# Routing rows of a decoder layer stacked in bf16, masked maxima in a tile of their own, and a new order of steps with 90 unread products

**Profiler page.** The page is one execution under the profiler, slowest core; times in us unless marked ns, Lnnn a source line. Parts: engine busy times, 40 slices in busy tenths (PEclk is TensorE's granted clock), DMA queues, the critical chain, the costliest instruction groups (busy, mean ns, idle before and its releaser), DMA issues. The chain is left out here.

```text
span 354.9 us, 7999 instructions
## 1 busy us (share of the span) xinstructions
PE 330.6 (93%) x2835; PEld 242.5 (68%) x2835; DVE 250.1 (70%) x839; ACT 191.6 (54%) x387; POOL 132.1 (37%) x214
## 2 busy tenths in 40 slices
PE   6789989999999999999999999999989999998993
PEld 6789866688756784876576958775655676643572
DVE  2842585248998735699998347899964868898636
ACT  4923835541358758342756874316789627456420
POOL 4382462325611432343554224432226635212301
PEclk9699999999999999999999999999999999899956
DMA  7945880376951016856620165763501063200001
GB/s 269 369 162 175 246 217 5 100 208 179 235 161 36 14 35 173 229 170 144 166 86 17 28 171 163 210 155 85 134 7 37 2 166 111 85 6 0 3 0 59
DMA packets 26360, 42.77 MB, mean 121 GB/s; under 512 B 7469, under 2 KB 18361, under 8 KB 24017
## 3 DMA queue, kind: packets, MB, share of 16 engines
q1 hardware_dynamic: 26009, 41.72, 42.0%
q10 hardware_dynamic: 312, 0.55, 0.4%
HBM read 29.48 MB, written 12.32 MB: 118 GB/s over the span
## 5 line engine op out<-in xcount | busy, mean ns | idle before, releaser
L752 ACT ACTIVATE pa<-bank_a 128x512 f32<-128x512 f32 x64 | 35.9, 601 | 15.0 <-PE bank_a L1206 13.4
L981 DVE CUSTOM_DVE_ANT_0 x<-bank_b,mraw 128x128 bf16<-128x128 f32 x192 | 42.2, 284 | 1.0 <-PE bank_b L1264 0.8
L890 DVE TENSOR_REDUCE nma<-bank_a 128x4 f32<-128x512 f32 x64 | 40.5, 681 | 1.6 <-PE bank_a L1189 1.2
L1095 PE MATMUL bank_a<-xH,wH 128*128 128x256 f32 x128 | 36.9, 289 | 0.6 <-DVE xL L871 0.6
L1096 PE MATMUL bank_a<-xL,wH 128*128 128x256 f32 x128 | 36.0, 281 | 0.0
L1097 PE MATMUL bank_a<-xH,wL 128*128 128x256 f32 x128 | 35.9, 281 | 0.0
L758 ACT ACTIVATE pb<-bank_b 128x512 f32<-128x512 f32 x54 | 30.0, 603 | 6.6 <-PE bank_b L1275 3.7
L881 DVE SCALAR_TENSOR_TENSOR qr<-bank_a,bqk,qkp 128x256 f32<-128x256 f32 x32 | 14.0, 478 | 24.7 <-ACT qkp L723 24.7
L628 POOL TENSOR_TENSOR qkp<-qr,qkp 128x512 bf16<-128x512 f32 x16 | 18.6, 1166 | 32.1 <-DVE qkp L886 32.1
L723 ACT ACTIVATE qkp<-bank_a,bqk 128x256 bf16<-128x256 f32 x32 | 13.4, 471 | 29.9 <-PE bank_a L1097 27.1
L743 ACT ACTIVATE bank_b<-mT 128x512 f32<-128x512 f32 x48 | 27.8, 608 | 2.4 <-DVE x2T L1051 1.1
(11 more groups left out here) (216 smaller groups left out, 825.3 us busy)
## 6 DMA issues: line engine op xcount, KB each, us to landing
scr_q<-qkp SPq DMA_DIRECT2D x8, 384.0 KB, 3.3
qs<-scr_q SPq DMA_DIRECT2D x8, 384.0 KB, 4.4
scr_k<-qkp SPq DMA_DIRECT2D x8, 384.0 KB, 2.9
ks<-scr_k SPq DMA_DIRECT2D x8, 384.0 KB, 4.7
scr_x<-xp SPq DMA_DIRECT2D x8, 384.0 KB, 2.7
qx<-scr_x SPq DMA_DIRECT2D x8, 384.0 KB, 4.0
wraw<-in_L_attn_attn_qkvw_dram SPq DMA_DIRECT2D x2, 1024.0 KB, 8.9
qs<-scr_q SPq DMA_DIRECT2D x8, 256.0 KB, 4.8
```

The source lines that it names most:

```text
L752: act.activation(pa[:, n % NP, :], pa_bank(i, *step)[:], ACT.Exp, scale=HD ** -0.5).then_inc(*ra.is_empty(i, *step))
L890: dve.tensor_reduce(nma[:, b, 4 * j:4 * j + 4], pa_bank(i, *step)[:].rearrange("p (m t) -> p m t", m=KT), AX.X, ALU.max, negate=True).then ...
L981: last = dve.tensor_tensor_reduce(unread[:, part * P:(part + 1) * P], pb_bank(i, *step)[:, r * P:(r + 1) * P], mraw[:], -1.0, -LOWEST, ALU ...
L1095: pe.matmul(dst, lh, rh, start=kt == 0, stop=False)
```

**Old kernel.**

| what | value |
|---|---|
| time, median of 3 runs | 356.28 us (354.99 to 358.32) |
| span of the profiled execution | 354.9 us |
| TensorE busy | 330.6 us (93%), 2835 products |
| TensorE weight loads busy | 242.5 us (68%) |
| VectorE busy | 250.1 us (70%) |
| ScalarE busy | 191.6 us (54%) |
| GpSimd busy | 132.1 us (37%) |
| DMA | 42.77 MB, mean 121 GB/s |

**Reference program.**

```python
def attn(x):                                   # 32 heads of 16
    q, k, v = split(x @ qkvw + qkvb)
    return (softmax(q @ k.T / sqrt(16)) @ v) @ ow + ob
def xattn(x):                                  # 8 groups of 4 heads
    return softmax(x_heads @ ctx.T / sqrt(16) + mask) @ ctx
def ffn(x):
    routing = softmax(x @ gate_w.T)            # 8 experts
    return (x * (routing @ in_channel_scale)) @ sign(weight).T \
           * (routing @ out_channel_scale) + bias
x = layernorm(x + attn(x))
x = layernorm(x + xattn(x))
x = layernorm(x + ffn(x))
```

**Modification.** The change does these things.

- ORDER is a new sequence of the same steps, with two set-up steps more (cs and csd), and UNREAD holds 90 unread products in place of 150.
- The exponentials of the routing (el, 8 values for each token) are split into three bf16 parts, laid as six blocks of 8 columns at a pitch of 16, by four operations on GpSimd (on VectorE in the last group). The input and output scales of the experts are split and stacked in six row blocks in the same way, once. Transposing and both scale products then work in bf16 on 96 rows.
- The bf16 output of the masked maxima, which nobody reads, goes to a tile of its own instead of x2, and their wait on the stores of x2 goes. rc gets memory of its own instead of sharing that of xr, and VectorE's waits for that sharing go.

```diff
--- before.py
+++ after.py
@@ -28,6 +28,8 @@
 HT = P // HD
 E = 8
 NPART = 3
+PITCH = 16
+RR = 6 * PITCH
 SR = 6 * HD
 SM = SR + NPART
...
 ORDER = steps("""
-    C0.w:0 A0.xt:0 A0.xt:1 C0.small A0.lc C0.vs B0.cp:0 C0.w:1 C0.w:2 C0.w:3 C0.w:4 A0.q:0 A0.q:1 A0.v:1 A0.ldq:0
-    A0.q:2 A0.q:3 A0.ldk:0 A0.ldk:1 A0.ldq:1 A0.v:0 A1.xt:0 A1.xt:1 B0.ctx:0 C0.ow C0.mask A1.q:0 A1.q:1 A0.s:0,0
...
+    C0.w:0 B0.cp:0 B0.cp:1 C0.w:1 C0.w:2 A0.lc C0.w:3 C0.w:4 A0.xt:0 C0.small C0.vs C0.sign C0.cs C0.ow A0.xt:1
+    A0.q:0 B0.ctx:0 A0.q:1 A0.ldq:0 A0.v:1 A0.q:2 A0.q:3 A0.v:0 A1.xt:0 A0.ldk:0 A0.ldk:1 A0.ldq:1 A1.xt:1 A1.q:0
...
-UNREAD = {('A', 1, 'q', 0): 1, ('A', 0, 's', 0, 0): 7, ('A', 0, 's', 0, 2): 1, ('A', 0, 's', 0, 7): 2,
-          ('A', 0, 'mt', 0): 6, ('B', 0, 'xt', 0): 4, ('A', 1, 'q', 2): 1, ('A', 1, 'q', 3): 1,
-          ('B', 0, 's', 0, 0): 5, ('B', 0, 'mt', 0): 9, ('A', 1, 's', 0, 6): 2, ('A', 1, 'mt', 0): 1,
-          ('B', 0, 'st', 0, 2): 1, ('B', 0, 'pv', 0, 0): 1, ('B', 0, 'ot', 0, 0): 1, ('B', 1, 'xt', 0): 1,
-          ('B', 0, 'is', 1): 3, ('B', 1, 'st', 0, 0): 7, ('A', 2, 'ct', 1): 1, ('B', 1, 'is', 1): 3,
-          ('B', 2, 'st', 0, 0): 1, ('B', 2, 'pv', 0, 0): 5, ('A', 3, 's', 1, 3): 2, ('A', 3, 's', 1, 7): 2,
-          ('B', 2, 's', 1, 0): 2, ('B', 2, 'st', 0, 7): 1, ('B', 2, 'rr', 0): 2, ('A', 3, 'ct', 1): 1,
-          ('B', 3, 'ctx', 1): 2, ('B', 3, 'xt', 1): 5, ('B', 2, 'rl', 1): 3, ('B', 2, 'rt', 1): 2,
-          ('B', 2, 'rr', 1): 2, ('B', 3, 's', 0, 1): 2, ('B', 3, 's', 0, 6): 1, ('B', 3, 's', 0, 7): 2,
-          ('B', 3, 's', 1, 0): 9, ('B', 3, 'mt', 0): 3, ('B', 3, 's', 1, 6): 3, ('B', 3, 's', 1, 7): 2,
-          ('B', 3, 'st', 0, 0): 6, ('B', 3, 'st', 0, 2): 4, ('B', 3, 'st', 0, 3): 1, ('B', 3, 'st', 0, 4): 1,
-          ('B', 3, 'ot', 0, 0): 4, ('B', 3, 'ot', 0, 1): 4, ('B', 3, 'st', 1, 5): 3, ('B', 3, 'pv', 1, 1): 2,
-          ('B', 3, 'ot', 1, 1): 1, ('B', 3, 'rl', 0): 2, ('B', 3, 'rt', 0): 4, ('B', 3, 'rr', 0): 2,
-          ('B', 3, 'cx', 1, 0): 3, ('B', 3, 'rt', 1): 1, ('B', 3, 'is', 1, 0): 2}
+UNREAD = {('A', 1, 'xt', 1): 1, ('A', 0, 's', 0, 0): 9, ('A', 0, 'st', 1, 0): 1, ('B', 0, 'xt', 0): 4,
+          ('B', 0, 's', 0, 3): 1, ('B', 0, 'cx', 1): 3, ('B', 1, 'rl', 0): 3, ('A', 2, 'mt', 1): 1,
+          ('B', 1, 'pv', 1, 1): 1, ('A', 2, 'ot', 1, 1): 2, ('B', 2, 'st', 0, 2): 2, ('B', 2, 'st', 0, 3): 1,
+          ('B', 2, 's', 1, 0): 3, ('A', 3, 'ct', 1): 3, ('B', 3, 'xt', 1): 3, ('B', 2, 'rl', 1): 2,
+          ('B', 3, 's', 0, 3): 3, ('B', 2, 'rr', 1): 5, ('B', 2, 'os', 1): 2, ('B', 3, 's', 1, 0): 7,
+          ('B', 3, 'mt', 0): 6, ('B', 3, 'st', 0, 0): 7, ('B', 3, 'pv', 0, 1): 1, ('B', 3, 'ot', 0, 1): 4,
+          ('B', 3, 'pv', 1, 1): 2, ('B', 3, 'cx', 1, 0): 9, ('B', 3, 'rr', 1): 4}
...
-        icf = sb("icf", [E, H], F32)
-        ocf = sb("ocf", [E, H], F32)
+        cs6 = sb("cs6", [RR, 2, H], BF16)
...
+        masked = sb("masked", [P, 8 * P], BF16)
...
-        rT = sb("rT", [E, TOK], F32)
+        es = sb("es_parts", [P, GB, 6, PITCH], BF16)
+        er = sb("er", [P, GB, E], F32)
+        rT = sb("rT", [RR, TOK], BF16)
...
-        rc = at("rc", [P, P], F32, xr)
+        rc = sb("rc", [P, P], F32)
...
+                elif thread == "C" and name == "csd":
+
+                    sp.wait_ge(cs_split, 4)
+                    for k, c in enumerate((0, 1, 2, 0, 1, 0)):
+                        sp.dma_start(cs6[k * PITCH:k * PITCH + E], cs_parts[:, c]).then_inc(cs_stacked, 16)
...
+            def split_routes(i, b):
+
+                rb.wait_emptied(pool, i, "rt", b)
+                if i == 0:
+                    pool.wait_ge(ld_zeros, 1)
+                pool.tensor_copy(es[:, b, 0:3, 0:E], el[:, b, :].rearrange("p (o e) -> p o e", o=1).broadcast_to([P, 3, E])).then_inc(route_split[b], 1)
+                pool.wait_ge(route_split[b], 4 * i + 1)
+                pool.tensor_tensor(er[:, b, :], el[:, b, :], es[:, b, 0, 0:E], ALU.subtract).then_inc(route_split[b], 1)
+                pool.wait_ge(route_split[b], 4 * i + 2)
+                pool.tensor_copy(es[:, b, 3:5, 0:E], er[:, b, :].rearrange("p (o e) -> p o e", o=1).broadcast_to([P, 2, E])).then_inc(route_split[b], 1)
+                pool.wait_ge(route_split[b], 4 * i + 3)
+                pool.tensor_tensor(es[:, b, 5, 0:E], er[:, b, :], es[:, b, 3, 0:E], ALU.subtract).then_inc(route_split[b], 1)
...
+                elif thread == "B" and name == "rt" and i < LAST:
+                    split_routes(i, step[1])
+                elif thread == "C" and name == "cs":
+                    pool.wait_ge(ld_cs, 32)
+                    pool.tensor_copy(cs_parts[:, 0], cs_raw[:]).then_inc(cs_split, 1)
+                    pool.wait_ge(cs_split, 1)
+                    pool.tensor_tensor(cs_rest[:], cs_raw[:], cs_parts[:, 0], ALU.subtract).then_inc(cs_split, 1)
+                    pool.wait_ge(cs_split, 2)
+                    pool.tensor_copy(cs_parts[:, 1], cs_rest[:]).then_inc(cs_split, 1)
+                    pool.wait_ge(cs_split, 3)
+                    pool.tensor_tensor(cs_parts[:, 2], cs_rest[:], cs_parts[:, 1], ALU.subtract).then_inc(cs_split, 1)
                 elif thread == "B" and name == "is" and i < NG - 1:
...
-                    act.activation(rT[:, tokens(step[1])], pb_bank(i, *step)[0:E, 0:P], ACT.Copy).then_inc(*rb.is_empty(i, *step))
+                    act.activation(rT[:, tokens(step[1])], pb_bank(i, *step)[0:RR, 0:P // 2].bitcast(BF16), ACT.Copy).then_inc(*rb.is_empty(i, *step))
...
-                    for k in range(GB):
-                        if earlier("ctx", k, place):
-                            dve.wait_ge(c_third[k], earlier("ctx", k, place))
...
-                    unread = x2[:, b, :].bitcast(BF16)
                     if g > 1:
                         rb.wait_emptied(dve, i, "s", b, g - 2)
-                    if i > 0:
-
-                        dve.wait_ge(out_stored[b], 16 * i)
+                    elif b > 0 or i > 0:
+                        rb.wait_emptied(dve, *((i, "s", 0) if b > 0 else (i - 1, "s", 1)), HT - 2 + g)
                     for r in range(4):
                         col = (4 * (g % 2) + r) * KT + g // 2
                         part = 4 * (g % 2) + r
-                        last = dve.tensor_tensor_reduce(unread[:, part * P:(part + 1) * P], pb_bank(i, *step)[:, r * P:(r + 1) * P], mraw[:], -1.0, -LOWEST,
+                        last = dve.tensor_tensor_reduce(masked[:, part * P:(part + 1) * P], pb_bank(i, *step)[:, r * P:(r + 1) * P], mraw[:], -1.0, -LOWEST,
                                                         ALU.add, ALU.min, nmb[:, b, col:col + 1])
                     last.then_inc(*rb.is_empty(i, *step))
                 elif thread == "B" and name == "ot":
...
+                    if i == LAST:
+                        dve.tensor_copy(es[:, b, 0:3, 0:E], el[:, b, :].rearrange("p (o e) -> p o e", o=1).broadcast_to([P, 3, E])).then_inc(route_split[b], 1)
+                        dve.wait_ge(route_split[b], 4 * i + 1)
+                        dve.tensor_tensor(er[:, b, :], el[:, b, :], es[:, b, 0, 0:E], ALU.subtract).then_inc(route_split[b], 1)
+                        dve.wait_ge(route_split[b], 4 * i + 2)
+                        dve.tensor_copy(es[:, b, 3:5, 0:E], er[:, b, :].rearrange("p (o e) -> p o e", o=1).broadcast_to([P, 2, E])).then_inc(route_split[b], 1)
+                        dve.wait_ge(route_split[b], 4 * i + 3)
+                        dve.tensor_tensor(es[:, b, 5, 0:E], er[:, b, :], es[:, b, 3, 0:E], ALU.subtract).then_inc(route_split[b], 1)
...
                 elif thread == "B" and name == "rr":
                     b = step[1]
-                    rb.wait_emptied(pe, i, "rt", b)
-                    pe.transpose(dst[0:E, 0:P], el[:, b, :], idf[:]).then_inc(*rb.is_full(i, *step))
+                    pe.wait_ge(route_split[b], 4 * i + 4)
+                    pe.transpose(dst[0:RR, 0:P // 2].bitcast(BF16), es[:, b].rearrange("p c e -> p (c e)"), idb[:]).then_inc(*rb.is_full(i, *step))
                 elif thread == "B" and name == "is":
                     b = step[1]
                     rb.wait_emptied(pe, i, "rr", b)
                     if i == 0 and b == 0:
-                        pe.wait_ge(ld_cs, 32)
+                        pe.wait_ge(cs_stacked, 96)
                     for k, kt in enumerate(tiles_of(i, step)):
-                        last = pe.matmul(dst[:, k * P:(k + 1) * P], icf[:, kt * P:(kt + 1) * P], rT[:, tokens(b)], start=k == 0, stop=True,
+                        last = pe.matmul(dst[:, k * P:(k + 1) * P], cs6[:, 0, kt * P:(kt + 1) * P], rT[:, tokens(b)], start=k == 0, stop=True,
                                          skip_group_check=True)
                     last.then_inc(*rb.is_full(i, *step))
                 elif thread == "B" and name == "os":
-                    pe.matmul(dst[:], rT[:, tokens(step[1])], ocf[:], start=True, stop=True).then_inc(*rb.is_full(i, *step))
```

(77 more changed lines are left out.)

70 lines of the change are left out of this document (17 added, 53 removed).

**Estimate beforehand.** TensorE was taken to bound the kernel, VectorE next. Savings of about 20, 4 and 4 us summed to 28 us of TensorE work; half, 13 to 14 us, was taken, so 356.3 becomes 343 us, range 333 to 356.

**Effect.** Change in run time: +4.3%.

The changed kernel takes 371.56 us (median of 4 runs, 370.57 to 372.56) against 356.03 us for the kernel before beside it: a ratio of 1.043, 95% interval 1.0387 to 1.0473. It is 15.5 us slower; I had forecast 13 us faster. Executions of one kernel differ by 1 to 3%, so every ratio and interval here compares the faster executions of the two kernels in one session, and need not be the quotient of the medians.

The account below looks back on a forecast made before the run.

Parts of the forecast that it names:

- set-up copies off TensorE: Copies in the set-up, listed among the added work as not on TensorE; no time was given for them.
- TensorE bounds the kernel, so work taken off it shortens the run: From 71 to 284 us TensorE is busy 33.5 to 35.3 of 35 or 36 us; removing 28 us shortens the run.
- halving: Of 28 us saved on TensorE, half, 13 to 14 us, was taken, for gaps, VectorE's small slack and tail waits.
- The unread products: 150 become 90; 60 fewer at 0.34 us each save about 20 us, some 33 of them between 71 and 284 us.
- in-scale groups: Input-scale products of the experts go from fp32 on 8 rows to bf16 on 96, saving about 4 us.
- out-scale groups: Output-scale products of the experts fall from 0.6 to 0.34 us each; 16 of them save 4 us.
- The operations ahead of the routing transpose: Four small operations per sequence on GpSimd, VectorE in the last group, counted as added work without a time.
- The other side that was named: a lower clock: Gaps the products filled lower the clock; 20 us of work at half speed costs 20 us, about 363; slower 0.09.

**Why the prediction was wrong.**

**The main cause.** The time was lost in the set-up, which the forecast did not look at. With the first steps in their old sequence and the split of the expert scales in a stretch where GpSimd has nothing to do, and all the rest as changed, the kernel took 359.97 us instead of 371.56: 11.6 of the 15.5 us by these medians, some 10 by the ratios to the kernel before (1.0146 instead of 1.043). What is left, a ratio of 1.0146 with an interval of 1.003 to 1.026, lies in the stage after the start, 73.2 us instead of 66.6, less some 4 us that the end gains.

**The new first steps were put at nothing.** That is the step that failed. The forecast named "set-up copies off TensorE" without a price and had no term at all for the new sequence of the first steps. Such steps are off TensorE but on the engines that feed it. In the new sequence ScalarE waits until 22.7 us for the feed-forward weight, then spends 6.3 us on signs and the output weight, and takes the first queries at 28.8 us instead of 19.3; VectorE casts the first tokens at 17.4 us instead of 7.7, and TensorE waits 12.0 us for it instead of 3.1; and the first sequence's self-attention maxima end at 63.2 us instead of 50.2. The two delays run side by side: with only the weights moved back the kernel took 370.50 us, with only the tokens moved back 371.77. With the whole old start it took 367.38, because the split of the expert scales, 6.5 us on GpSimd over 8 partitions, now stood ahead of the context and the maxima; moving this too gave 359.97.

**"TensorE bounds the kernel, so work taken off it shortens the run": the work went, the time did not.** This step failed too, and it carried the gain. TensorE's busy time fell by 21.9 us. In the long stage from group 1's to the last group's exponentials it fell from 195.7 to 180.6 us at the same mean clock of 0.99, and the stage took 203.3 us instead of 202.3: all of the work that went there came back as idle time. The kernel before without 53 of its 150 unread products took 358.11 us, a ratio of 1.006 (0.9975 to 1.0145), so leaving out such products alone gives nothing either. I had allowed for gaps by halving; for the unread products of that stage, nothing would have been right. Why they give nothing is only partly shown: in the one profile of that kernel, its slowest run, TensorE's groups of unread products took 14.5 us less, yet its whole busy time fell by 1.5 us only, with the granted clock at 0.93 and 0.95 in two windows where it had been 1.00.

**The sizes of the work.** The unread products were sized about right: 0.34 us each, 20 us for 60, and their groups' busy time fell from 46.3 to 26.2 us. Four in a row in the chain of the kernel before take 0.93 us, 0.23 each, so the larger figure holds the ends of short rows of products and stretches at half clock. The scale products saved more than forecast: the in-scale groups fell from 10.3 to 3.2 us (forecast 4 saved), the out-scale groups from 9.6 to 3.1 (forecast 4 saved). The forecast kept the number of rows, and it halved: 64 to 32 and 16 to 8, as the trace has two rows for an fp32 product of the scales and one for a bf16 product. These three come to 33.7 us, the forecast's to 28, and TensorE's whole busy time fell by 21.9 only: groups overlap in time, and the products that stayed became slower, the 256 products of the self-attention scores with a mean of 233 ns instead of 220. None of these sizes is what failed.

**The operations ahead of the routing transpose.** The forecast added them without a price. In the old sequence, where the transpose follows at once, TensorE waited 9.6 us for them, and the kernel with the parts of the change alone and the split of the expert scales out of the way took 365.47 us (ratio 1.023, interval 0.998 to 1.047, so not settled by the ratio). In the changed kernel TensorE waits for them about 1 us. This is what the new sequence does well.

**The other side that was named: a lower clock.** The forecast had it that gaps which the products filled would lower the clock, and that this would cost time. The first half is borne out: the mean granted clock fell from 0.966 to 0.938, in the first third, where TensorE has longer idle stretches; and with 31 unread products put back between 44 and 120 us into the kernel of 359.97 us, the clock rose from 0.81 to 0.94 and from 0.80 to 0.86 in two windows there. The second half is not: that kernel took 361.20 us (ratio 1.013, 1.007 to 1.019) against 359.97 (1.015, 1.003 to 1.026). So no run shows that the lower clock cost any of the 15.5 us; nor is it shown that it costs nothing, as the products that raise it take time too. The 363 us named for this side lie nearer to the result than the forecast, but by luck: they were worked out from half speed, and the loss came from the set-up.

**What stays open.** Of the 6.6 us that the stage after the start is longer, 4.3 are idle time of TensorE and 2.3 are busy time, the latter at a mean clock of 0.87 instead of 1.00 and with 1.2 us of set-up transposes that the kernel before has ahead of this stage. The waits are for VectorE's maxima above all, 4.7 us instead of 0.3; which steps of the new sequence make them was not tried. What the tiles of their own for rc and the masked maxima gave was not measured alone either.

**What to carry to other kernels.**

Where every engine walks one list of steps, an early place for a step can cost little in work and much in waits, on its own engine and on those that it feeds: look at each set-up step for the transfer it waits for and the engine that it holds, and give it the latest idle place before its first reader. A high busy share of an engine that also runs filler says little; take the filler out first and see whether the time moves, and look at the clock and the idle time of that run before the filler is called free. When two chains end at nearly the same time, moving one alone shows almost nothing, so they have to be moved together before either is called harmless.
